# A 14-group conv and FFN pipeline: the order of loads, statistics and evictions in the fill, and layer 1's bank and the order of the last groups

**Trace summary.** How to read it: one execution, slowest core, us unless ns; L and a number is a source line. 1 busy time by engine, 2 the same in 40 slices (tenths; PEclk the granted TensorE clock), 3 DMA queues, 4 the chain that set the end, 5 groups by cost and what they waited for, 6 DMA issues and landing times.

```text
span 157.6 us, 4004 instructions; the slowest of 8 cores (156.4 to 157.6 us)
## 1 busy us (share of the span) xinstructions
PE 143.9 (91%) x1265; PEld 88.3 (56%) x1265; DVE 134.2 (85%) x507; ACT 108.7 (69%) x223; POOL 117.3 (74%) x287
## 2 busy tenths in 40 slices
PE   7988879899789999999999999999999999987950
PEld 3444433265257584857667584857465657765730
DVE  0589759889999999898989998897979898799982
ACT  3039981758576889798988989798766464665620
POOL 8577830934644999898997999899959999995700
PEclk9999999999999999999999999999999999999996
DMA  5667637062451150636132710235021400004374
GB/s 145 168 204 243 132 100 170 23 163 62 120 107 72 35 135 0 168 121 132 48 72 106 269 31 0 63 139 153 4 52 55 182 0 4 0 6 197 120 315 183
DMA packets 6724, 16.95 MB, mean 108 GB/s; under 512 B 944, under 2 KB 2992, under 8 KB 6704
## 3 DMA queue, kind: packets, MB, share of 16 engines
q1 hardware_dynamic: 6560, 16.56, 35.0%
q10 hardware_dynamic: 144, 0.15, 0.4%
HBM read 7.13 MB, written 6.42 MB: 86 GB/s over the span
## 4 chain that ended last, share of the span: by engine, by line
PE 69%; DVE 12%; DMA 7%; POOL 4%; ACT 3%; issue 3%; SPq 1%; POOLq 0%; DVEq 0%
PE p L446 17%; PE p L472 10%; PE pm L525 9%; PE p L525 7%; DMA xo_sb<-x_dram 7%; PE pt L402 6%; PE p L421 6%; PE ph L512 5%; PE p L557 3%; POOL z_sb L928 3%; DVE l_sb L1038 1%; DVE xo_sb L1225 1%; PE ph L489 1%; ACT win L696 1%; PE pt L571 1%
## 5 line engine op out<-in xcount | busy, mean ns | idle before, releaser
L914 POOL TENSOR_SCALAR xo_sb<-xo_sb,rs_sb 128x128 f32<-128x128 f32 x98 | 52.3, 546 | 0.2
L928 POOL TENSOR_SCALAR z_sb<-xo_sb,rs_sb 128x128 f32<-128x128 f32 x60 | 34.3, 584 | 2.7 <-POOL rs_sb L902 2.7
L446 PE MATMUL p<-win,late_sb 128*32 128x448 f32 x336 | 34.3, 539 | 1.8 <-issue 1.0
L898 POOL TENSOR_SCALAR rs_sb<-stats 128x14 f32<-128x14 f32 x19 | 5.4, 282 | 25.7 <-DVE rs_sb L1105 25.5
L746 ACT ACTIVATE h_sb<-ph 123x512 f32<-123x512 f32 (+1 forms) x38 | 19.8, 522 | 5.9 <-PE ph L512 5.6
L446 PEld LDWEIGHTS p<-win,late_sb 128*32 128x32 f32 x336 | 10.8, 109 | 21.0 <-issue 20.8
L1049 DVE BATCH_NORM_STATS2 stats<-xo_sb 128x6 f32<-128x256 f32 x42 | 16.9, 417 | 5.8 <-DMA xo_sb<-x_dram 5.8
L696 ACT ACTIVATE win<-p,bn_bias,bn_scale 64x448 f32<-64x448 f32 x28 | 20.2, 721 | 2.1 <-PE p L421 1.0
L726 ACT ACTIVATE z_sb<-xo_sb,rs_sb 128x128 f32<-128x128 f32 x38 | 16.5, 489 | 6.9 <-POOL rs_sb L902 6.7
L525 PE MATMUL pm<-h_sb,late_sb 123*126 123x256 f32 (+1 forms) x108 | 21.3, 336 | 0.0
L525 PEld LDWEIGHTS pm<-h_sb,late_sb 123*126 123x126 f32 x108 | 17.0, 188 | 3.6 <-issue 2.2
(11 more groups left out here) (114 smaller groups left out, 252.6 us busy)
## 6 DMA issues: line engine op xcount, KB each, us to landing
out_dram<-xo_sb SPq DMA_DIRECT2D x14, 448.0 KB, 2.9
xo_sb<-x_dram SPq DMA_DIRECT2D x13, 448.0 KB, 3.9
win<-win SPq DMA_DIRECT2D x24, 114.0 KB, 2.3
late_sb<-late_dram SPq DMA_DIRECT2D x1, 544.0 KB, 3.7
win<-win SPq DMA_DIRECT2D x4, 85.5 KB, 2.2
xo_sb<-x_dram SPq DMA_DIRECT2D x1, 256.0 KB, 3.2
xo_sb<-x_dram SPq DMA_DIRECT2D x1, 192.0 KB, 4.8
early_sb<-early_dram ACTq DMA_DIRECT2D x1, 145.0 KB, 3.4
```

The source lines that it names most:

```text
L446: last = nc.tensor.matmul(p2[32 * b:32 * b + 32, 0:NH].rearrange("p (k a) -> p k a", k=NK), v2_sb[:, h, dx + 1, HALF * o:HALF * o + HALF], ...
L914: last = nc.gpsimd.tensor_scalar(o_sb[:, v, j], o_sb[:, v, j], rs_sb[:, w, 2, NJ + j:NJ + j + 1], rs_sb[:, w, 1, NJ + j:NJ + j + 1], ALU.m ...
L928: last = nc.gpsimd.tensor_scalar(z_sb[:, v, j], x_sb[:, v, j], rs_sb[:, v, 0, j:j + 1], rs_sb[:, v, 1, j:j + 1], ALU.mult, ALU.add)
```

**Old kernel.**

| what | us |
|---|---|
| time, median of 3 (range) | 159.36 (159.12 to 160.1) |
| the profiled execution's own time | 159.44 |
| its span, slowest core (all cores 156.4 to 157.6) | 157.6 |
| TensorE busy | 143.9 (91%) |
| VectorE busy | 134.2 (85%) |
| GpSimd busy | 117.3 (74%) |
| ScalarE busy | 108.7 (69%) |
| TensorE / VectorE / ScalarE busy from 60 to 100 us | 40.00 / 36.40 / 35.31 |
| TensorE / VectorE busy from 130 to 140 us | 9.37 / 8.19 |
| share of TensorE in the chain that ended last | 69% |

**Computes.**

```python
x = x + conv_block(ln_c(x))        # layer norm over the channels, then:
#   h = relu(bn1(conv1x1(x, w1)))              128 -> 64
#   h = relu(bn2(conv3x3(h, w2, groups=32)))   64 -> 64
#   relu(bn3(conv1x1(h, w3)) + ln_c(x))        64 -> 128
t = x as tokens
x_bd = ln_t(t)
# x_ge: 8 positions x 40 features, made from comparisons and argmax of x_bd
def pipeline(h, W, b):             # once with Wa, ba and once with Ws, bs
    for i in range(3):
        h = einsum('bspd,od->bspo', h, W[i]) + b[i]
        if i < 2: h = relu(h)
    return h
# the result nibbles and the carry are rounded, one-hot coded, and added to x_bd
out = t + ffn(x_bd)
```

**Patch.**

- Loads: group 5's load is issued ahead of the row copies of group 0 and waits for group 3's load; group 6's is issued one step earlier.
- Statistics: steps 6 to 8 of VectorE have lists of their own. Step 6 ends its moments without a tile of group 5; step 7 takes group 5's statistics, then the inverse of group 4, then `split_layer0`, then group 6's statistics, then the residual of group 0.
- ScalarE: the root of group 4 goes between the two halves of a `win_out`; for groups 5 and 6 `normalise_act` moves behind `win_out`, and `zt_out` of group 4 ahead of a root.
- End: layer 1's first part of groups 10 to 12 goes to bank `p2` and waits for `h2_ready` and its own eviction instead of `yt_ready`; for group 12 it goes ahead of layer 2 of group 11. ScalarE evicts `h0` of group 12 ahead of the last root. Parts 4 to 7 of `post` of groups 7 and 8 move from behind the last statistics to behind the first half of the last residual.

```diff
+H1_APART = 10
@@ layer1_rows
+            elif c == 0 and g >= H1_APART:
+                bank, first, n = p2, 0, 2 * P
@@ load
-                    elif g < 5:
+                    elif g < 6:
                         sp.wait_ge(x_loaded[g - 2], 16)
@@ SyncE's steps
                     if step < FILLED:
-                        at(step, GROUPS, load)
+                        if step < FILLED - 1:
+                            at(step, GROUPS, load)
+                        if step == FILLED - 2:
+                            at(step + 1, GROUPS, load)
                         at(step - 4, GROUPS, copy_rows)
+                        if step == FILLED - 1:
+                            at(step + 1, GROUPS, load)
                     elif step < DRAINS:
                         at(step - 4, GROUPS, copy_rows)
-                        at(step, GROUPS, load)
+                        if step > FILLED:
+                            at(step, GROUPS, load)
@@ layer1
-                    if c == 0 and 1 <= g < GROUPS - 1:
+                    if c == 0 and 1 <= g < H1_APART:
                         pe.wait_ge(yt_ready, g)
+                    if c == 0 and g >= H1_APART:
+                        pe.wait_ge(h2_ready, GROUPS)
+                        pe.wait_ge(h1_ready, 2 * (g - 1) + 1)
@@ TensorE, step LAST_CONV + 1
+                        at(step - 8, GROUPS, layer1, 0)
                         at(step - 9, GROUPS, layer2)
-                        at(step - 8, GROUPS, layer1, 0)
@@ ScalarE, steps below FILLED
                         at(step - 3, GROUPS, win_out, 0)
+                        if step == FILLED - 1:
+                            at(step - 1, GROUPS + BEHIND, roots)
                         at(step - 3, GROUPS, win_out, 1)
                         at(step - 2, GROUPS, zt_out)
-                        if step == FILLED - 1:
-                            at(step - 1, GROUPS + BEHIND, roots)
@@ ScalarE, step FIRST_FEATURES
                         at(step - 3, GROUPS, win_out, 1)
+                        at(step - 2, GROUPS, normalise_act, 0)
                         at(step - 2, GROUPS, normalise_act, 1)
@@ ScalarE, steps up to LAST_ROWS
                         at(step - 3, GROUPS, win_out, 1)
+                        if step == FILLED + 1:
+                            at(step - 2, GROUPS, normalise_act, 0)
...
                         at(step - 5, GROUPS, h2_out)
+                        if step == FILLED:
+                            at(step - 2, GROUPS, zt_out)
                         at(step - 1, GROUPS + BEHIND, roots)
...
-                        at(step - 1, GROUPS, normalise_act, 0)
                         if step > FIRST_FEATURES:
+                            at(step - 1, GROUPS, normalise_act, 0)
                             at(step - 1, GROUPS, normalise_act, 1)
@@ ScalarE, step LAST_CONV + 1
+                        at(step - 8, GROUPS, h0_out, 0)
                         at(step - 2, GROUPS + BEHIND, roots)
-                        at(step - 8, GROUPS, h0_out, 0)
@@ VectorE, step FILLED (6), was part of one list for steps 6 to 8
+                        at(step - 3, GROUPS + BEHIND, inverse, 0)   # and parts 1 to 3
+                        at(step - 2, GROUPS, stats1, 0)             # and parts 1, 2
+                        at(step - 2, GROUPS + BEHIND, odd_stats)
+                        at(step - 2, GROUPS + BEHIND, moments)
+                        split_conv3(0)
+                    elif step == FILLED + 1:
+                        at(step - 2, GROUPS, stats1, 0)             # and parts 1, 2
+                        at(step - 3, GROUPS + BEHIND, inverse, 0)   # and parts 1 to 3
+                        split_layer0(0)
+                        at(step - 1, GROUPS, stats1, 0)             # and parts 1, 2
+                        at(step - 7, GROUPS, residual, 0)           # and part 1
+                        at(step - 7, GROUPS, stats2, 0)             # and parts 1, 2
+                        at(step - 2, GROUPS + BEHIND, odd_stats)
+                        at(step - 2, GROUPS + BEHIND, moments)
@@ VectorE, step LAST_CONV + 1
                         at(step - 3, GROUPS + BEHIND, inverse, 3)
+                        at(step - 12, GROUPS, post, 4)
                         at(step - 7, GROUPS, residual, 0)
+                        at(step - 12, GROUPS, post, 5)
+                        at(step - 12, GROUPS, post, 6)
+                        at(step - 12, GROUPS, post, 7)
                         at(step - 11, GROUPS, post, 0)
...
                         at(step - 2, GROUPS + BEHIND, moments)
-                        at(step - 12, GROUPS, post, 4)
-                        at(step - 12, GROUPS, post, 5)
-                        at(step - 12, GROUPS, post, 6)
                     elif step == LAST_CONV + 2:
                         at(step - 3, GROUPS + BEHIND, inverse, 0)
-                        at(step - 13, GROUPS, post, 7)
```

More of the change, by code:

```diff
@@ L753, in h1_out @@
                     else:
-                        bank, first, lo, n = ((p1, 0, 0, 2 * P), (pm, P, 2 * P, 3 * P))[part]
+                        bank, first, lo, n = ((p2 if g >= H1_APART else p1, 0, 0, 2 * P), (pm, P, 2 * P, 3 * P))[part]
                         act.wait_ge(h1_psum, 3 * g + (1, 3)[part])
@@ L814, in _ @@
                         at(step - 8, GROUPS, h0_out, 0)
-                        at(step - 2, GROUPS, zt_out)
+                        if step > FILLED:
+                            at(step - 2, GROUPS, zt_out)
                         at(step - 8, GROUPS, h0_out, 1)
@@ L1242, in _ @@
                         at(step - 4, 1, fold_conv3)
-                    elif step < FEATURED:
-                        at(step - 12, GROUPS, post, 4)
-                        at(step - 7, 1, split_layer0)
+                    elif step == FILLED:
                         at(step - 3, GROUPS + BEHIND, inverse, 0)
-                        at(step - 12, GROUPS, post, 5)
[L1248 to L1252, removed]
-                        at(step - 2, GROUPS, stats1, 1)
-                        at(step - 3, GROUPS + BEHIND if step > FILLED else 0, inverse, 1)
-                        at(step - 12, GROUPS, post, 6)
[L1256 to L1263, removed]
-                        at(step - 2, GROUPS, stats1, 2)
@@ new lines, in _ @@
+                        at(step - 3, GROUPS + BEHIND, inverse, 1)
+                        at(step - 3, GROUPS + BEHIND, inverse, 2)
+                        at(step - 3, GROUPS + BEHIND, inverse, 3)
+                        at(step - 2, GROUPS, stats1, 0)
+                        at(step - 2, GROUPS, stats1, 1)
+                        at(step - 2, GROUPS, stats1, 2)
+                        at(step - 2, GROUPS + BEHIND, odd_stats)
+                        at(step - 2, GROUPS + BEHIND, moments)
@@ new lines, in _ @@
+                        split_conv3(0)
+                    elif step == FILLED + 1:
+                        at(step - 2, GROUPS, stats1, 0)
+                        at(step - 2, GROUPS, stats1, 1)
+                        at(step - 2, GROUPS, stats1, 2)
+                        at(step - 3, GROUPS + BEHIND, inverse, 0)
+                        at(step - 3, GROUPS + BEHIND, inverse, 1)
+                        at(step - 3, GROUPS + BEHIND, inverse, 2)
+                        at(step - 3, GROUPS + BEHIND, inverse, 3)
+                        split_layer0(0)
+                        at(step - 1, GROUPS, stats1, 0)
+                        at(step - 1, GROUPS, stats1, 1)
+                        at(step - 1, GROUPS, stats1, 2)
@@ L1265, in _ @@
                         at(step - 7, GROUPS, residual, 0)
                         at(step - 7, GROUPS, residual, 1)
-                        at(step - 11, GROUPS, post, 0)
                         at(step - 7, GROUPS, stats2, 0)
-                        at(step - 11, GROUPS, post, 1)
                         at(step - 7, GROUPS, stats2, 1)
-                        at(step - 11, GROUPS, post, 2)
                         at(step - 7, GROUPS, stats2, 2)
-                        at(step - 11, GROUPS, post, 3)
+                        at(step - 2, GROUPS + BEHIND, odd_stats)
@@ new lines, in _ @@
+                        at(step - 2, GROUPS + BEHIND, moments)
+                    elif step == FILLED + 2:
+                        at(step - 3, GROUPS + BEHIND, inverse, 0)
+                        at(step - 3, GROUPS + BEHIND, inverse, 1)
+                        at(step - 3, GROUPS + BEHIND, inverse, 2)
+                        at(step - 3, GROUPS + BEHIND, inverse, 3)
+                        at(step - 7, GROUPS, residual, 0)
+                        at(step - 7, GROUPS, residual, 1)
+                        at(step - 7, GROUPS, stats2, 0)
+                        at(step - 7, GROUPS, stats2, 1)
+                        at(step - 7, GROUPS, stats2, 2)
```

**After the run.** Change in run time: -1.1%.

The changed kernel takes 157.9 us (median of 6 runs), the kernel before 159.55 us in the same comparison. The ratio is 0.9889 with a 95% interval of 0.9859 to 0.9918: 1.1% faster. One of the six runs, 160.57 us, fell into a slow state in which some cores take longer whatever the kernel, and the ratio leaves it out.

A forecast was written before the change was run, and what follows sets the result against it. TensorE was taken as the limit from about 31 to 135 us. From 159.36 us, 1.2 for the fill and 0.5 for the end were subtracted, giving 157.7 us, 8 times in 10 within 156.9 to 159.2.

The forecast's parts named there:

- TensorE is the limit in the middle, so what is won in the fill is carried to the end: From about 31 to 135 us: TensorE limits, so getting its real work earlier in the fill should shorten the whole time.
- The fill gives 1.2 us: Start of the kernel: regained TensorE waits, partly offset by later z tiles of group 5, counted as 1.2 us.
- The wait of the first conv2 for copied rows, 0.8 us, is regained by the earlier load: In the fill: TensorE regains 0.8 us at the first conv2, whose copied rows stood behind group 5's load.
- Most of the 0.98 us ahead of the fourth conv2 goes once win_out is ahead of normalise_act: In the fill: rows leave ScalarE earlier, so TensorE regains most of its 0.98 us wait.
- VectorE's longer lists could make TensorE wait: Steps 7 and 8: late residual and moments, two TensorE waits of some 0.8 us, costly post: 160.9 us; over 1% slower 0.08.
- The end gives 0.5 us: Last groups: layer 1 drops 0.9 us of yt waits, post fills up to 1.0 us of VectorE's wait; counted 0.5 us.

The follow-up runs named there:

- the fill's part alone: The changed kernel with layer 1's bank, waits and place, ScalarE's h0 and the moved post undone: 158.56 us, ratio 0.9938 to the kernel before.
- the end's part alone: The kernel before with only layer 1's bank and place, h0 ahead of the last root and the moved post: 159.02 us, ratio 0.9964.

**Why the prediction was right, and where its steps missed.**

**Main cause.** The kernel got 1.1% faster (ratio 0.9889, 159.55 to 157.9 us) because waits of TensorE and VectorE at both ends went away while the stretch between, where TensorE is busy without a gap, was only shifted. With the fill's part alone the ratio was 0.9938, with the end's part alone 0.9964; together that makes 0.9902. On the mean of the cores the last features came 1.70 us earlier, 0.85 up to the conv2 of group 5 and 0.85 behind it. In the fill the largest item is TensorE's wait ahead of the fourth conv2, 0.56 us on the mean of the cores, which went to nothing because the copied rows of the next group now land in time; at the end it is 1.7 us of post that no longer stand ahead of VectorE's last inverse.

**"TensorE is the limit in the middle, so what is won in the fill is carried to the end."** Held for the middle. TensorE is busy for 50.00 of 50 us from 50 to 100 us in both kernels. With the fill's part alone, the stretch from group 5's conv2 to the last features took 95.12 us, before 95.11. But the limit starts later than the forecast's "about 31 us": from 31 to 50 us TensorE was busy 16.84 of 19 us in the kernel before, and its waits there are what the fill's part won.

**"The fill gives 1.2 us."** The size depends on what is counted: 1.6 us on core 0, from which I read all rows and which was the slowest before, but 0.85 us on the mean of the cores. Of that, 0.7 us are the stretch from group 3's transposes to group 5's conv2 (29.05 to 28.33; a second kernel with the old fill had 28.83, so 0.5 to 0.7), and the rest is the moment when the first groups arrive, which scatters from run to run. Within the stretch, core 0 won 0.85 us at the first conv2, 0.68 ahead of group 4's transposes and 0.98 ahead of the fourth conv2, and gave back 0.67 ahead of group 5's transposes and 0.38 ahead of the next; that makes 1.46 of its 1.52. On the mean of the cores the same five are 0.40, 0.21, 0.56, 0.32 and 0.18, which makes 0.67 of 0.72. The forecast had the first, the third and, without a size, the fourth. The 0.68 it had left out: it is what the earlier inverse of group 4 gave TensorE.

**"The wait of the first conv2 for copied rows, 0.8 us, is regained by the earlier load."** Right in kind. On the mean of the cores it was 0.4 us (start of the first conv2 behind group 3's transposes: 1.31 before, 0.91 after), and the order of loads alone brought it (0.93). The Trainium skill, in "DMA: Bandwidth & Descriptors", section "Queues, rings and completion order", says that each DMA engine takes the descriptors of a queue in ring order. The trace agrees: in the kernel before, group 5's load was issued at 16.73 us and landed at 22.16, the copies were issued behind it at 18.84 and 19.48, and TensorE waited until 23.08; each of the two landed in 3.3 us, against 2.3 us for copies with nothing ahead of them. On three cores an 8 KB instruction packet held the last four packets by another 0.2 us. But the order of loads alone brought no time that could be measured on the slowest core (ratio 0.9989, interval 0.9964 to 1.0014) and 0.19 us of mean span.

**"Most of the 0.98 us ahead of the fourth conv2 goes once win_out is ahead of normalise_act."** It went, and this order mattered more than I took it to; but why the wait was so long I had only half. With ScalarE's old order back in the changed kernel, the stretch of the fill took 28.88 us instead of 28.33, and the mean span over all runs was 0.56 us longer, of the 0.72 that the fill's part gives. ScalarE's old list makes a finished window wait for scales that VectorE doesn't have yet (1.59 us on core 0), so the copies of its rows go out late. That alone would cost nothing: on the cores where they land in 2.3 us, conv2 follows conv1 without a gap. Four kernels were measured with that old order, on 32 cores: the gap stands on the 23 of them on which a 16 KB instruction packet held the last 4 of the copies' 128 packets, so that the second copy took 3.6 to 4.5 us. The earlier copies are through before that packet comes. That they get out of its way was not foreseen, and this part of the gain is luck. In the changed kernel all cores take 28.30 to 28.40 us for the stretch, with ScalarE's old order 28.16 to 30.27. The slowest core, which sets the time, was 0.97 us above the mean of the cores before and 0.72 us after, so the narrowing gives about 0.25 us.

**"VectorE's longer lists could make TensorE wait", the strongest way to slower.** It didn't come about in the change: TensorE waited 0.67 us for group 5's tiles on core 0, once, and 0.38 us ahead of the next transposes. The mechanism is real, though: with the loads put back and the new lists kept, the ratio was 1.0063 and the fill 30.29 us. The lists pay only with the loads that they need.

**"The end gives 0.5 us."** This term was mis-sized: it is 0.86 us (95.12 to 94.26). I had seen that both engines must gain, but counted the post only as filling a wait of up to 1.0 us and took little for what it leaves: 1.7 us of post stood between the last moments and the last inverse, on the path that sets the end. With the bank freed and post left there, the stretch from group 5's conv2 to the last features took 95.01 us, 0.11 less than without the end's part, and TensorE waited 1.10 us for the last features. Post moved as well, it took 94.26. What post gives without the freed bank was not run.

The forecast of 157.7 us for a measured 157.9 therefore stands on the right places with two terms off in opposite directions: the fill less than 1.2 us on the mean of the cores, the end more than 0.5. That they cancel in the sum is luck.

**What to carry to other kernels.**

When a pipeline is full in the middle, look at both ends as stretches of their own, and in each list of an engine look for an item whose input is late standing ahead of one whose input is ready and whose result starts a DMA: moving the second ahead was worth 0.56 of the fill's 0.72 us here. Change loads and the lists that use them together: the loads alone gave 0.9989, the lists without the loads 1.0063. On several cores read every core's timeline before sizing a term: of two waits that core 0 had with 0.78 and 0.98 us, the mean over the cores was 0.34 and 0.56. And where a small copy lands late on some cores and not on others, look among the DMA queues for one that isn't the program's own.

**What the runs showed of the hardware.**

A DMA can be held by packets of kind "instruction", which the program doesn't issue. Of the 32 cores of four kernels, 23 had such a packet of 16 KB (queue q8, 0.9 to 1.9 us long) among the packets of two row copies. There the last 4 of their 128 packets (3 on one core) started only 0.2 to 1.2 us behind the others, about when that packet ended, and the second copy landed in 3.6 to 4.5 us. On the other 9 no such packet came in its course, and it landed in 2.3 to 2.6 us. A load issued 0.64 us behind the copies doesn't explain it: on core 6 of the kernel before it was there too, and the copy landed in 2.3 us. What decides when the packet comes (at 33 to 35 us on some cores, from 36.9 us on others) isn't settled by these runs.

A wait doesn't only cost its own length. With the loads put back, three of eight cores had the granted clock of TensorE fall to near 0.5 after idle times of 2.08, 2.00 and 2.34 us ahead of group 5's transposes, and the same work behind it took 4.32 to 4.60 us instead of 3.01 to 3.05 on the others. Core 5 was idle longer at the same place, 2.43 us, and kept its clock: 1.00 in the stretch after it.

```profile
38.70:42.00 3.30, 3.29 (x37) 2.22 (x41) 3.16 (x17) 1.12 (x2) 0.58 (x3) 1.00 0.44 127
```

So the length of the last gap alone didn't decide it. In other runs of this kernel other cores had the lower mean clock (0 and 5 in one, 2 and 4 in another); eight of its nine runs had at least one core at 0.976 to 0.981, the kernel before 3 of 30. The Trainium skill, in "TensorE: Matmul & The Clock Gate", Part 1, says that the clock's state follows recent activity and that the point of change varies between runs of one kernel; the spread over cores and runs agrees with that. Why core 5 was spared isn't settled by these runs.

That page also says that the clock of a whole die is held below full speed once three of its cores run dense matmuls. Here the granted clock was 1.00 from 50 to 100 us on core 0 of both kernels with TensorE busy throughout, and the mean over the span of the profiled execution was 0.990 or more on every core after the change; the measurement decides.
